# An attention and feed-forward layer on one core: a group loop turned across its boundary, turned tokens held on chip, and one 260-column product per tile for means and variances

**Profiler page.** One profiled execution on the slowest core, in us unless ns is written; L12 is line 12 of the kernel. 1 busy time (PEld: TensorE's weight loads), 2 busy tenths in 40 slices (PEclk: granted clock), 3 DMA queues, 4 the chain that ended last, 5 costly groups with the idle time before them and its releaser, 6 DMA issues. The chain is left out here.

```text
span 5422.0 us, 87793 instructions
## 1 busy us (share of the span) xinstructions
PE 3991.8 (74%) x22724; PEld 2262.4 (42%) x22724; DVE 3637.7 (67%) x15533; ACT 3162.2 (58%) x5196; POOL 1685.5 (31%) x1119
## 2 busy tenths in 40 slices
PE   6578888777627776776677677767876777677779
PEld 5434444344414443344344434433443444344434
DVE  2222322788778886888688778868886888688821
ACT  1011111688527875886588568857884788478700
POOL 0000000354214433443354244424542444244300
PEclk8788888567656765667567666765675667566789
DMA  2220001100100001001100100010001000100044
GB/s 95 89 88 40 39 40 44 36 22 18 45 15 18 22 32 38 19 19 34 37 20 20 46 26 17 22 45 22 22 22 45 23 18 28 44 19 22 23 146 136
DMA packets 135206, 210.97 MB, mean 39 GB/s; under 512 B 30265, under 2 KB 97349, under 8 KB 130117
## 3 DMA queue, kind: packets, MB, share of 16 engines
q1 hardware_dynamic: 85510, 154.09, 8.5%
q10 hardware_dynamic: 49120, 50.71, 2.7%
HBM read 151.53 MB, written 53.22 MB: 38 GB/s over the span
## 5 line engine op out<-in xcount | busy, mean ns | idle before, releaser
L883 POOL TENSOR_TENSOR near<-side,gap 128x512 f32<-128x512 fp8e4 (+14 forms) x480 | 1070.4, 2248 | 1844.1 <-DVE gap L1280 1144.5
L1053 ACT ACTIVATE junk<-gap,thr 128x512 fp8e4<-128x512 f32 (+14 forms) x960 | 1204.3, 1255 | 265.0 <-DVE thr L1165 223.9
L913 PE MATMUL at_ps_s<-at_kt,at_qt 32*128 32x512 f32 (+3 forms) x2560 | 987.7, 906 | 284.5 <-DVE gap L1144 241.0
L1193 DVE MAX8 cand<-near 128x8 f32<-128x128 f32 (+20 forms) x5280 | 932.6, 252 | 75.7 <-POOL near L883 65.8
L945 PE MATMUL at_ps_o<-pt,v_sb 128*32 128x128 f32 x8704 | 544.9, 329 | 553.5 <-ACT pt L1037 549.5
L1144 DVE TENSOR_SCALAR_CACHE_REDUCE gap<-at_ps_s 128x1024 f32<-128x1024 f32 (+7 forms) x768 | 670.0, 910 | 350.2 <-PE at_ps_s L920 184.9
L933 PE MATMUL at_ps_t<-at_id_sb,gap 128*128 128x128 f32 x4352 | 832.2, 334 | 0.0
L1037 ACT ACTIVATE pt<-at_ps_t 128x512 f32<-128x512 f32 x1088 | 633.3, 593 | 318.2 <-PE at_ps_t L933 317.3
L1053 ACT ACTIVATE side<-gap,thr 128x512 fp8e4<-128x512 f32 (+14 forms) x480 | 601.6, 1253 | 271.4 <-DVE thr L1183 250.1
L1280 DVE SCALAR_TENSOR_TENSOR gap<-gap,cut,exps 128x512 f32<-128x512 f32 (+14 forms) x480 | 653.4, 1415 | 133.6 <-issue 88.3
L933 PEld LDWEIGHTS at_ps_t<-at_id_sb,gap 128*128 128x128 f32 x4352 | 592.0, 170 | 239.6 <-issue 230.8
(11 more groups left out here) (172 smaller groups left out, 3710.5 us busy)
## 6 DMA issues: line engine op xcount, KB each, us to landing
f_xt<-xt_d SPq DMA_DIRECT2D x128, 512.0 KB
qk_d<-qk SPq DMA_DIRECT2D x16, 1024.0 KB, 3.9
xin<-x SPq DMA_DIRECT2D x16, 512.0 KB, 3.9
xt_d<-xt ACTq DMA_DIRECT2D x16, 512.0 KB, 2.7
h_xt<-xt_d ACTq DMA_DIRECT2D x4, 2048.0 KB, 14.1
w_sb<-wqk SPq DMA_DIRECT2D x8, 1024.0 KB, 6.7
at_kt<-qk_d SPq DMA_DIRECT2D x8, 1024.0 KB, 6.9
at_qt<-qk_d SPq DMA_DIRECT2D x128, 64.0 KB, 2.6
```

The lines of the kernel that those rows point to most:

```text
L883: nc.gpsimd.tensor_tensor(near[:, r % 2, 0:n], side[:, r, 0:n], gap_of(s, r, n), ALU.mult).then_inc(near_ready, 1)
L913: mm = pe.matmul(ps_s[:, ch % 2, k:k + w], qt[rows, s % 4], kt[rows, k0 + k:k0 + k + w], start=True, stop=not diagonal, skip_group_check=True)
L1053: nc.scalar.activation(signs, gap_of(s, r, N), ACT.Sign, bias=thr[:, s % 3, r:r + 1], scale=-ODD, accum_out=sums[:, s % 2, n, r:r + 1], sa ...
L1193: last = V.max(cand[:, r, p], near[:, r % 2, p * N // PARTS:(p + 1) * N // PARTS])
```

**Old kernel.**

| what | value |
|---|---|
| time, median of 3 runs | 5421.88 us (5415.79 to 5432.88) |
| the profiled execution's own time | 5423.82 us |
| its span | 5422.0 us |
| PE busy / PEld busy | 3991.8 us (74%) / 2262.4 us |
| DVE busy / ACT busy / POOL busy | 3637.7 (67%) / 3162.2 (58%) / 1685.5 us (31%) |
| first projection product of the heads stage | 294.8 us |
| loads of k for attention, first and last of 8 | issued at 943.1 and 4606.6 us, so 523.4 us a group |
| mean granted TensorE clock | 0.697 of full speed |

**Computes.**

```
xn   = layernorm(x)                          # x: 2048 tokens x 1024, fp32
q, k, v = xn Wq', xn Wk', xn Wv'             # 32 query heads of 32, 8 key/value heads (8 groups of 4 heads)
q, k = rope(q), rope(k)
draft = q k'; future keys masked out
keep the largest 205 scores of each row      # exact top-k: max(128, 2048 - int(0.9*2048)) = 205
attn = softmax(q k' / sqrt(32), kept keys only) v;  att = attn Wo'
H = xn W' + b;  z = xn A                     # feed-forward
w = router(H[odd tokens, :8], z[odd tokens] LiMEs')    # 8 experts, per pair of tokens
out = x + att + H + ((z * (w LiMEs)) B) / 2
```

**Patch.**

1. Tokens: the turned tiles go to a buffer of all 16 tiles that stays on chip through the heads stage (they are still stored to HBM for attention), and the loop over tile pairs is unrolled.
2. Heads: no load of the turned tokens; weights of the next groups are loaded ahead. Means and second moments come from one product per tile, with the query tile as weights and a 260-column matrix (128 for the moments, 4 for the means, 128 of the identity, which returns the query tile turned), through three PSUM buffers; ScalarE copies 132 columns, VectorE multiplies and reduces.
3. Attention: the loop over groups is turned. Steps 0 to 2 of the first group stand ahead of it; one iteration runs steps 3 to 18, of which 16 to 18 are at once the end of one group and the start of the next; the last group stands behind it. The loop has a hint for its back edge, and the order of the loads on SP is written out anew.

```diff
+def hinted(nc, engine, times):
+    return nc.Fori(0, times, engines=(engine,), hint_back_edge=True)

 # tokens
-            with dve.Fori(0, T // 2 - 1) as i:          # and on act, pe
+            for i in range(T // 2 - 1):
 ...
-                act.wait_ge(stored[h], PRIMED + 32 * i)
-                act.wait_ge(gate_ready, PRIMED + two_before(i, h))
-                nc.scalar.activation(xt[:, h], ps_t[:, h]..., ACT.Copy).then_inc(xt_ready, 1)
+                nc.scalar.activation(xt[:, 2 * i + h], ps_t[:, h]..., ACT.Copy).then_inc(xt_ready, 1)

 # heads, SP
+            for h in range(2):
+                sp.dma_start(w_sb[:, h], wqk[h]).then_inc(w_in[h], 16)
-            with sp.Fori(0, G // 2) as i:
+            with sp.Fori(0, G // 2 - 1) as i:
                 for h in range(2):
                     g = 2 * i + h
-                    sp.wait_ge(proj_ready, PRIMED + 2 * UNITS * i)
-                    sp.dma_start(w_sb[:, h], wqk[g]).then_inc(w_in[h], 16)
+                    sp.wait_ge(proj_ready, PRIMED + UNITS * g + UNITS)
+                    sp.dma_start(w_sb[:, h], wqk[g + 2]).then_inc(w_in[h], 16)
+                    store(i, h)
 # heads, PE
-                    for j in range(4):
-                        ...
-                        pe.matmul(ps_p[:, j % 2], cb[:], qk[:, 1, bass.ts(j, 512)], start=True, stop=True).then_inc(moment_prod, 1)
-                    pe.wait_ge(prod_ready, PRIMED + 4 * g + 4)
-                    pe.wait_ge(stat_ready, PRIMED + g)
-                    for t in range(T):
-                        pe.matmul(ps_s[:, bass.ts(t, R)], prod[:, bass.ts(t, P)], hs_sb[:], ...)
-                        mm = pe.matmul(ps_s[:, bass.ds(T * R + t * R, R)], qk[:, 1, bass.ts(t, P)], kmb[:], ...)
-                    mm.then_inc(square_ready, 1)
+                    for t in range(T):
+                        if t % 4 == 0:
+                            pe.wait_ge(part_ready, PRIMED + UNITS * g + 4 + t // 4 + 1)
+                        pe.wait_ge(prod_ready, PRIMED + T * g + (t - 2 if t >= 3 else 0))
+                        pe.matmul(ps_m[t % 3], qk[:, 1, bass.ts(t, P)], mix[:], start=True, stop=True).then_inc(square_ready, 1)
 # heads, ACT
-                act.dma_start(xt[:, 4 * n:4 * n + 4], xt_d[4 * n:4 * n + 4]...).then_inc(x_in[n], 16)
+                act.wait_ge(stat_ready, PRIMED + g)
+                for t in range(T):
+                    act.wait_ge(square_ready, PRIMED + T * g + t + 1)
+                    nc.scalar.activation(qrow[:, t], ps_m[t % 3][:, P:2 * P + R], ACT.Copy).then_inc(qrow_ready, 1)
 # heads, DVE
-                for j in range(4):
-                    dve.wait_ge(moment_prod, PRIMED + 4 * g + j + 1)
-                    V.tensor_tensor(prod[:, bass.ts(j, 512)], ps_p[:, j % 2], qk[:, 1, bass.ts(j, 512)], ALU.mult).then_inc(prod_ready, 1)
+                for t in range(T):
+                    dve.wait_ge(qrow_ready, PRIMED + T * g + t + 1)
+                    V.tensor_tensor(prod[:, bass.ts(t, P)], ps_m[t % 3][:, 0:P], qrow[:, t, R:R + P], ALU.mult).then_inc(prod_ready, 1)
+                    if t % 4 == 3:
+                        dve.wait_ge(prod_ready, PRIMED + T * g + t + 1)
+                        last = V.tensor_reduce(sg[:, 2, bass.ts(t // 4, 4 * R)], prod[...].rearrange("p (n d) -> p n d", d=HD), AX, ALU.add)

 # attention
+        LAST = G - 1
+        def steps(first, last):
+            def known(v):
+                return v >= 0 and (v < NB or not last)
+            def searched(v):
+                return known(v) and plan.search[v]
+            return (range(0, 3) if first else range(3, NB + 3)), known, searched
 # each of PE, ACT, DVE, POOL
-            with pe.Fori(0, G) as g:
-                for k in range(NB + 3):
+            def program(g, first, last):
+                ks, known, searched = steps(first, last)
+                for k in ks:
+            program(0, True, False)
+            with hinted(nc, mybir.EngineType.PE, LAST) as g:
+                program(g, False, False)
+            program(LAST, False, True)
 # attention, SP: inside the loop, behind the loads of tiles 6 to 15
+                load_q(g, NB)
+                load_tile(g, T - 3)
+                load_q(g, NB + 1)
+                load_tile(g, T - 2)
+                load_q(g, NB + 2)
+                load_k(g, 1)
+                load_q(g, NB + 3)
+                load_tile(g, T - 1)
+                load_tile(g, T)
+                load_guess(g, 1)
+                load_q(g, NB + 4)
+                load_forward(g, 1)
+                load_tile(g, T + 1)
+                load_q(g, NB + 5)
+                load_tile(g, T + 2)
+                load_v(g, 1)
```

More of the change, by code:

```diff
@@ L249, in _ @@
             copy_turned(0, 0)
-            with act.Fori(0, T // 2 - 1) as i:
+            for i in range(T // 2 - 1):
                 for h in range(2):
@@ L292, in _ @@
             turn(0, 0)
-            with pe.Fori(0, T // 2 - 1) as i:
+            for i in range(T // 2 - 1):
                 for h in range(2):
@@ L482, in heads_program, with store @@
         UNITS = 8
+        ps_m = [ps_k[:, 0, 0:2 * P + R], ps_k[:, 1, 0:2 * P + R], ps_s[:, 0:2 * P + R]]
         @block.sync
         def _(sp):
-            with sp.Fori(0, G // 2) as i:
+            def store(i, h):
+                g = 2 * i + h
+                sp.wait_ge(part_ready, PRIMED + UNITS * g + 4)
+                sp.dma_start(qk_d[g, 0], qk[:, 0]).then_inc(stored, 16)
+                sp.wait_ge(part_ready, PRIMED + UNITS * g + 8)
+                sp.dma_start(qk_d[g, 1], qk[:, 1]).then_inc(stored, 16)
+                sp.wait_ge(stat_ready, PRIMED + g + 1)
+                sp.dma_start(stat_d[g], stat[:]).then_inc(stored, 16)
+            for h in range(2):
+                sp.dma_start(w_sb[:, h], wqk[h]).then_inc(w_in[h], 16)
+            with sp.Fori(0, G // 2 - 1) as i:
                 for h in range(2):
                     g = 2 * i + h
-                    sp.wait_ge(proj_ready, PRIMED + 2 * UNITS * i)
-                    sp.dma_start(w_sb[:, h], wqk[g]).then_inc(w_in[h], 16)
[L491 to L498, removed]
+                    sp.wait_ge(proj_ready, PRIMED + UNITS * g + UNITS)
+                    sp.dma_start(w_sb[:, h], wqk[g + 2]).then_inc(w_in[h], 16)
+                    store(i, h)
+            for h in range(2):
+                store(G // 2 - 1, h)
             sp.wait_ge(stored, PRIMED + 48 * G)
@@ L666, in __init__ @@
     def __init__(self):
-        self.tile = batches()
+        self.tile = 2 * batches()
         self.keys = [P * (b + 1) for b in self.tile]
@@ L674, in __init__ @@
         self.search0 = before(self.search)
-        self.n = len(self.tile)
+        self.n = len(batches())
         widest = lambda first, slots: max(self.tile[first::slots]) + 1
@@ L822, in _ @@
                 sp.dma_start(dst[:], src).then_inc(consts_in, 16)
[L823 to L840, removed]
-                    sp.wait_ge(f_summed, PRIMED + T * g + (t - 1 if t >= 2 else 0))
-                    sp.dma_start(f_xt[:, t % 2], xt_d[t]).then_inc(f_tile_in[t % 2], 16)
-                    sp.dma_start(f_zp[:, t % 2], zp_d[:, bass.ts(t, P)]).then_inc(f_tile_in[t % 2], 16)
-                load_tile(0)
-                load_tile(1)
-                for s in range(4, NB):
-                    load_q(s)
-                    if s >= 5:
-                        load_tile(s - 3)
-                for t in range(NB - 3, T):
-                    load_tile(t)
@@ new lines, in load_k, with load_guess, load_v @@
+            def load_k(g, d):
+                sp.wait_ge(scores_ready, PRIMED + CH * g + CH * d)
+                sp.sem_inc(load_turns)
+                sp.dma_start(kt[:], qk_d[g + d, 0]).then_inc(qk_in, 16)
+            def load_guess(g, d):
+                sp.wait_ge(thr_ready[2], PRIMED + SE * g + SE * d)
+                sp.sem_inc(load_turns)
+                sp.dma_start(guess[:], stat_d[g + d].rearrange("p a (t r) -> p a t r", r=R)).then_inc(guess_in, 16)
+            def load_v(g, d):
+                sp.wait_ge(pv_done, PRIMED + BL * g + BL * d)
+                sp.sem_inc(load_turns)
+                sp.dma_start(v_sb[:], vt_d[:, :, g + d].rearrange("t p d -> p t d")).then_inc(v_in, 16)
@@ new lines, in load_forward, with load_q @@
+            def load_forward(g, d):
+                sp.wait_ge(f_summed, PRIMED + T * g + T * d)
+                sp.sem_inc(load_turns)
+                sp.dma_start(f_weights[:], wf[:, :, bass.ds((g + d) * P, P)]).then_inc(f_weights_in, 16)
+                sp.dma_start(f_bias[:], bb[:, bass.ds((g + d) * P, P)]).then_inc(f_weights_in, 16)
+            def load_q(g, s):
+                sp.wait_ge(scores_ready, PRIMED + CH * g + (plan.chunk0[s - 3] if s >= 4 else 0))
+                sp.sem_inc(load_turns)
+                sp.dma_start(qt[:, s % 4], qk_d[g + s // NB, 1, :, bass.ts(plan.tile[s], P)]).then_inc(q_in[s % 4], 16)
@@ new lines, in load_tile @@
```

(135 more changed lines are left out.)

124 lines of the change are left out of this document (57 added, 67 removed).

**Estimate beforehand.** TensorE was taken to limit heads and VectorE to be fullest in attention, except at group boundaries, where all engines drain. Savings of 99 + 30 + 26 + 168 = 323 us gave 5099 us; predicted 5100 us, range 5035 to 5205 us.

**After the run.** The kernel now needs 3.4% less time.

The changed kernel took 5237.33 us (median of 4 runs, 5225.98 to 5242.40) against 5420.35 us before: a ratio of 0.9656 with a 95% interval from 0.9632 to 0.9680. It is faster by 183 us where about 320 us had been forecast.

| stretch | before, us | after, us | difference | forecast |
|---|---|---|---|---|
| start to the first projection product of heads | 294.8 | 262.0 | -32.8 | -30 |
| heads, from there to attention's first load of k | 648.3 | 567.1 | -81.2 | -99 - 26 |
| attention, from there to output's first product | 4252.6 | 4175.9 | -76.7 | -168 |
| output | 226.3 | 226.1 | -0.2 | 0 |

The account below looks back on a forecast made before the run.

Parts of the forecast that it names:

- Waits for loads: Heads stage: TensorE's waits go, 30 us won on the turned tokens and 26 us on three waits for weights.
- One product per tile: Heads, means and moments: sixteen 260-column products replace the 512-column and two four-column products; net 12.4 us a group, 99 us.
- The seamless boundary between two groups of attention: Attention, where one group ends and the next begins: engines no longer drain; 24 us times seven boundaries, 168 us.
- The strongest way to end slower: Loops' back edges keep the 8.35 us restart, boundary gives nothing, heads' tile work runs serially: 5632 us; slower had chance 0.03.

**Why the forecast of 5100 us missed.**

The kernel took 5237 us, 183 us less than before and 137 us more than forecast. The gain has three parts. In the two traces, which lie 191 us apart, they are 33 us from not reading the turned tokens back, 81 us in the heads stage, and 77 us in attention. The direction was right, and the three sources of the gain were those of the forecast. Two of their sizes were off, and one cost had not been thought of. The main cause of the miss is attention's group boundaries: turning the loop gave 99 us at them where 168 us had been forecast. Of the 132 us by which the traces fall short of the forecast's 323 us, that is 69; 53 are the product for means and moments, 24 are longer steps inside the groups, and the loads gave 12 us more than forecast.

- *Waits for loads, forecast 30 us for the turned tokens and 26 us for weights: right.* TensorE's first projection product started 32.8 us earlier, and the three waits for weights (25.6 us) went. They gave more than that: with the old products kept and only the loads and the buffer of tokens changed, seven of the eight groups of the heads stage took 74.6 to 75.5 us each, where two of the kernel before had taken 80 us with the granted clock at 0.84, and the stage was 35 us shorter (613.0 against 648.3 us).
- *One product per tile, forecast 12.4 us a group or 99 us: too large.* With the old products put back in the changed kernel, the heads stage was 46 us longer, and the kernel took 5306.58 us. First, the 15.2 us a group for the two four-column products was the sum of two busy times that overlapped; together they filled about 12 us. Second, the new product took 10.0 us a group in sixteen tiles and not 8.5. The stretch shrank from 17.5 to 10.0 us in the last group. Third, the lower clock level moved. With the old products it fell on them (0.71 to 0.80 over their stretch in every group); the new product ran at 1.00, and in six of the seven groups that follow another the lower level fell on the turning of k, which took 11.0 us at a granted clock of 1.00 and 16.7 us at 0.59 with the same instructions. The Trainium skill's page "TensorE: Matmul & The Clock Gate", section "What's actually happening", says that the array's clock is passed or held back by how busy TensorE has just been; the trace agrees in so far as the same stretch shows both levels, though nothing here shows why a given group got the lower one.
- *The seamless boundary between two groups of attention, forecast 24 us times seven, 168 us: the main miss.* The step that failed is "at the rate of the stretch before, that work needs 13 us, so a seamless boundary gives 27 us". The 40 us window around the boundary was sized alone, as if its work could run at VectorE's busy share of the stretch ahead of it (43.1 of 50 us). Over the five steps that share the boundary's work, VectorE did the same 83 us before and after, and the time fell from 130.3 to 115.4 us, so 15 us. VectorE stayed idle for 32 us there. The largest part, 11.9 us, is one step in which a tile is probed while the tile before it is too short to need a selection, so that nothing fills VectorE's waits: that step took 18.8 us with VectorE busy for 6.9. This is read from the timeline; no run changed the order of the tiles. The other 20 us are 3.8 to 6.2 us of idle time in each of the four steps beside it. At the first boundary, whose steps hold the exact search, only 5.5 us were won. All seven gave 99 us, 69 less than forecast. With the turned loop alone in the kernel before, the time was 5358.76 us, 62 us less, and the five boundaries behind the first fell from 130 to 115 us there too.
- *The cost that was missing: steps got longer inside the turned loop.* The eleven steps of a group away from the boundary grew from 389 to 392 us, 24 us over eight groups, and the one step that runs an exact search (a bisection of 31 rounds; it is counted with a boundary) from 104 to 116 us. With VectorE's groups written out as straight code the kernel took 5178.37 us, 59 us less than as changed; those steps fell to 387 us and the bisection's to 104.2 us. So the loss lay in VectorE's own instruction stream as the turned loop with its hint runs it; the kernel before looped over the groups too and did not have it. The branch over the exact search took 129 ns in the turned loop, 67 ns before and 56 ns in straight code. That alone is not the cause: without the hint at the back edge it took 56 ns too, and yet the step with the exact search took 113.3 us, and its rounds 76 us against 80 with the hint and 70 in straight code (from the first branch back to the last). The rival explanation, that ScalarE's store of an attention tile had been moved among the probes, was tested by putting the store back alone: 5229.92 us, within the spread, with the same waits. How much of the 59 us is branches and how much the register handling of the loop was not separated, and part of it is no recovered loss: straight code was quicker than the kernel before, too.
- *The strongest way to end slower, a restart of 8.35 us at each back edge of the loop in the middle of full work:* it did not come. Without the hint that restart takes 2.7 to 2.9 us, with it 0.5 us, and the kernel without the hint took 5228.11 us, no different. In the kernel before, VectorE's next record stood 2.8 to 4.0 us behind the branch. In the boundary with the 8.35 us this was 4.0 us; then 1.8 us passed until TensorE's first scores were there, and the last 2.6 us have no releaser in the trace. The Trainium skill's page "Runtime: NRT & Kernel Launch", section "Instruction fetch mechanics", says that a taken branch to code outside the window at hand stalls until the code is fetched; the 2.8 us without the hint agrees with that. It also says that long straight code streams in by itself, and the run with VectorE's groups written out agrees: it was the fastest of all.

By the run with the turned loop alone, 62 of the 183 us are the loop's; the other 121 us are the heads stage's and the loads', which the traces put at 114 us.

**What to carry to other kernels.**

Size a pipeline's boundary over all the steps that share its work and not over the hole that the profile shows: the work that fills the hole leaves its neighbours, and a step without a partner keeps its chain of waits. Two groups of instructions that alternate on TensorE have busy times that overlap, so take the stretch between the first and the last from the timeline. Where the fullest engine runs a loop with branches inside, look at how long its branch instructions and the rounds of its inner loops take, and try straight code for that engine alone; here it was worth 59 us, a third of what the whole change gave.

**What the runs showed of the hardware that was not expected.**

- A compare-and-branch on VectorE took 56 to 67 ns (median) in straight code and in loops without the hint, and 123 to 129 ns inside the hinted loop. The Trainium skill's page "Advanced Engine Details and Errata", section "Control Flow Timing", has about 108 ns; the runs show two levels, one on each side of it.
- The back edge of a loop of 1848 VectorE instructions (2450 records with those of its queue) cost 2.7 to 2.9 us from the branch to the next record without a hint and 0.47 to 0.49 us with one.
- The bisection's loop of 31 rounds, with the same VectorE instructions, took 70.3 us from its first branch back to its last with straight code around it, 70.4 us in the kernel before, 76.4 us in the turned loop without the hint and 79.9 us with it. Which property of the program around it sets this is not shown.
- The same attention source took 4175.9 us in the changed kernel and 4201.6 us behind a heads stage with other instructions. Differences of this size, 0.6% and less, between such kernels need a stretch of the trace, and not only the time, to be put down to a cause.
